# Written-out steps, a new order of the tail and a ring of seven buffers for x3 in a 16-image metaformer kernel

### What is the reference?

```python
# layer 0
x = x + L0_conv(_ln_c(x), w)          # depthwise 3x3, taps are sign(w)
t = tokens(x)
t = t + L0_ffn(_ln_t(t), ...)         # 4 experts, 96 -> 384 -> gelu -> 96,
                                      # top 2 gates weigh the experts' outputs
# layer 1
x = x + L1_conv(_ln_c(x))             # num / (d * norm), nan -> 1:
                                      #   s = box5(x); num = box20(s * s)
                                      #   d = box20(box5(x * x))   (box20 over the channels)
t = tokens(x)                         # this sum is "x3" in the kernel
t = t + L1_ffn(_ln_t(t), ...)         # "norm 4" is this _ln_t

def _L1_ffn_ref(x, W1, b1, W2, b2):
    h = bitlinear(x, W1, b1)          # sign(W - group mean), then + b
    h = gelu(h)
    return bitlinear(h, W2, b2)
# bitlinear ends with, for each of 5 groups of 3 images (the sixteenth image is in none, its rows are 0):
#   gamma = max(abs(group)); clip(group * 128 / (gamma + 1e-5), -128 + 1e-5, 128 - 1e-5)
```

### Which lines change?

x3 lives in a ring of seven buffers, image b in buffer b mod 7, and is read there both by norm 4 and by the output; x3k, x3kk and their copies are gone. Before it writes a slot GpSimd waits until the output that read it is done. All steps are written out. ScalarE applies the second half of norm 4 ahead of the weighing of segment 0. VectorE adds expert 1 behind the last taps. In the last step and in the tail many operations change place: the clips of hq begin in the last step, norm 3 of image 15 is applied by VectorE, the clips of the last two images of the last group go to GpSimd, window_ratio is split around other work, the denominators' channel windows come earlier on TensorE, and the last image's product is made half by half.

```diff
--- before.py
+++ after.py
@@ -133,6 +133,8 @@
 GATE_READ, GATE_X, GATE_DONE = 1, 3, 15
 
 X3_NUM, X3_DONE = 2, 4
+
+X3_SLOTS = 7
 
 
 
...
@@ -181,9 +183,7 @@
         minus_half = sb("minus_half", [TP, TILES])
 
         tok = [sb(f"tok{i}", [TP, TILES, CH]) for i in range(GROUP)]
-        x3 = [sb(f"x3_{i}", [TP, TILES, CH]) for i in range(GROUP)]
-        x3k = [sb(f"x3k{i}", [TP, TILES, CH]) for i in range(GROUP)]
-        x3kk = [sb(f"x3kk{i}", [TP, TILES, CH]) for i in range(GROUP)]
+        x3 = [sb(f"x3_{i}", [TP, TILES, CH]) for i in range(X3_SLOTS)]
 
...
@@ -402,14 +401,9 @@
 
             return aux[2] if not steady and n == -1 else aux[1]
 
-        def run_steps(eng, step, first=-1):
-
-            for n in range(first, 3 * GROUP - 1):
-                step(n, n % GROUP, n // GROUP, False)
-            with eng.Fori(2, GROUPS - 1) as g:
-                for j in range(GROUP - 1, 2 * GROUP - 1):
-                    step(g * GROUP + j, j % GROUP, g + j // GROUP, True)
-            for n in range(LAST - 1, IMAGES):
+        def run_steps(step, first=-1):
+
+            for n in range(first, IMAGES):
                 step(n, n % GROUP, n // GROUP, False)
 
         block = ctx.enter_context(nc.Block())
...
@@ -588,10 +582,10 @@
                                   fw2s[:, c, :], start=(c == 0), stop=(c == HCH - 1))
                 last.then_inc(y2p_ready, 1)
 
-            def last_out(src, banks, base):
+            def last_out(src, banks, clipped, base):
 
                 for c in range(HCH):
-                    pe.wait_ge(last_h2, base + c + 1)
+                    pe.wait_ge(clipped, base + c + 1)
                     for h in range(2):
                         for o, t in enumerate(range(*HALF[h])):
                             last = mm(banks[h][0:TP, o * CH:(o + 1) * CH], src[:, c, t * TP:(t + 1) * TP],
@@ -830,8 +824,8 @@
                     pe.wait_ge(ln_done[4], 2 * b + 2)
                     pe.wait_ge(gelu_done, n * CHUNKS + CHUNKS - 2)
                     to_channels(u2, 1, hp[0], u2T_ready)
-                    pe.wait_ge(bias_added, 2 * n + 2)
-                    to_channels(u2, 0, aux[1], u2T_ready)
+                    pe.wait_ge(y1_copied, 2 * HCH * d + 5)
+                    to_channels(u2, 0, aux[0], u2T_ready)
                 chunks(22, 23)
                 if doing_m and doing_a:
                     if doing_c:
@@ -853,11 +847,11 @@
                 copied = 2 * HCH * d
                 pe.wait_ge(y1_copied, copied)
                 pe.wait_ge(u2l_ready, 2 * d + 2)
+                pe.wait_ge(bias_added, 2 * b + 2)
                 for c, h, bank in last_hidden:
                     binary_hidden(c, h, bank)
                 pe.wait_ge(part_ready, SEGS * IMAGES)
-                last_out(hq, yp, 0)
-                spread_maxima(0, 128, GROUPS, aux[0][:, 384:512])
+                last_out(hq, yp, last_h2, 0)
                 pe.wait_ge(ln_done[3], b + 1)
                 pe.wait_ge(y1_copied, copied + 3)
                 window_rows(xn3, 0, aux[2], box, boxs_ready)
@@ -865,31 +859,33 @@
                 pe.wait_ge(sq_ready, b + 1)
                 pe.wait_ge(y1_copied, copied + 2 * HCH)
                 window_rows(sq3, 0, aux[1], boxn, boxq_ready)
+                spread_maxima(0, 128, GROUPS, aux[0][:, 384:512])
                 window_rows(sq3, 1, hp[2], boxn, boxq_ready)
+                pe.wait_ge(qs_ready, 2 * b + 1)
+                window_channels(qs, 0, 1, den_ready)
                 pe.wait_ge(s2_ready, 2 * b + 2)
+                pe.wait_ge(qs_ready, 2 * b + 2)
+                window_channels(qs, 1, 2, den_ready)
+                last_out(y1[0], last_banks[0], last_h2, HCH)
                 pe.wait_ge(gall_ready[0], GROUPS)
                 spread_maxima(1, TP, GROUPS - 1, aux[0][0:TP, 384:384 + TP])
-                last_out(y1[0], last_banks[0], HCH)
-                pe.wait_ge(s2_ready, 2 * b + 1)
-                pe.wait_ge(qs_ready, 2 * b + 1)
-                window_channels(qs, 0, 1, den_ready)
-                pe.wait_ge(qs_ready, 2 * b + 2)
-                window_channels(qs, 1, 2, den_ready)
-                pe.wait_ge(y2_ready, 2 * f + 1)
-                last_out(y1[1], last_banks[1], 2 * HCH)
                 pe.wait_ge(den_copied, 2 * b + 1)
                 window_channels(s2, 0, 1, num_ready)
                 pe.wait_ge(den_copied, 2 * b + 2)
                 window_channels(s2, 1, 2, num_ready)
+                pe.wait_ge(y2_ready, 2 * f + 2)
+                last_out(y1[1], last_banks[1], pool_h2, 0)
                 pe.wait_ge(gall_ready[1], GROUPS - 1)
                 pe.wait_ge(y2_ready, 2 * (f + 1) + 1)
-                last_out(y1[2], last_banks[2], 3 * HCH)
+                pe.wait_ge(pool_h2, 2 * HCH)
+                for h in range(2):
+                    binary_out(y1[2], h, last_banks[2][h])
                 spread_maxima(1, TP, GROUPS, aux[0][0:TP, 384:384 + TP])
 
             pe.wait_ge(warm_set, 1)
             keep_warm(7)
             pe.wait_ge(const_loaded, 16 * CONST_LOADS)
-            run_steps(pe, step)
+            run_steps(step)
             tail()
 
 
...
@@ -919,12 +915,14 @@
                                              gates[j][:, t * EXPERTS + e:t * EXPERTS + e + 1])
                     last.then_inc(part_ready, 1)
 
-                def chunks(first, end):
+                def chunks(first, end, between=None):
                     for k in range(first, end if doing_m else first):
                         if k + 3 < CHUNKS:
                             gelu(k + 3, n)
                         elif doing_a:
                             gelu(k + 3 - CHUNKS, a)
+                        if between:
+                            between()
                         if k % HCH == HCH - 1:
                             weigh(k // HCH)
 
...
@@ -975,7 +973,8 @@
                     for t in range(t0, t1):
                         last = nc.scalar.activation(dst[:, t, :], src[:, t, :], ACT.Identity, bias=shift[k][:, t:t + 1],
                                                     scale=rstd[k][:, t:t + 1])
-                    last.then_inc(ln_done[k], 1)
+                        if t + 1 in (HALF[0][1], TILES):
+                            last.then_inc(ln_done[k], 1)
 
                 chunks(0, 1)
                 if doing_a:
@@ -984,7 +983,7 @@
                 if doing_a:
                     pad(1, 2)
                 if doing_c:
-                    ln_apply(4, x3[sd], u2, d, 0, 4)
+                    ln_apply(4, x3[d % X3_SLOTS], u2, d, 0, 4)
                 if not steady and n == -1:
                     act.wait_ge(fw_loaded, 16 * FW_LOADS)
                     nc.scalar.copy(fw1h[CH:KROW, :], fb1_raw[CH:KROW, :]).then_inc(bias_high_ready, 1)
@@ -1001,9 +1000,10 @@
                     nc.scalar.copy(fw1h[0:CH, :], hp[2][0:CH, 0:HID])
                     nc.scalar.copy(fw1l[0:CH, :], hp[2][0:CH, 0:HID])
                     nc.scalar.copy(fw2s[:, :, :], yp[0][:, 0:HCH * CH].rearrange("p (k c) -> p k c", k=HCH)).then_inc(signs_copied, 1)
-                chunks(2, 3)
                 if doing_c:
-                    ln_apply(4, x3[sd], u2, d, 4, TILES)
+                    chunks(2, 3, lambda: ln_apply(4, x3[d % X3_SLOTS], u2, d, 4, TILES))
+                else:
+                    chunks(2, 3)
                 chunks(3, 4)
                 if doing_c:
                     high(u2h, 0, aux[0], u2T_ready, d, u2h_ready)
@@ -1041,18 +1041,7 @@
                 chunks(9, 10)
                 if doing_c and doing_m:
                     y1_copy(0, 1, 2)
-                if doing_b:
-                    for f in images_f:
-
-                        if steady or n >= 2 + 2 * GROUP:
-                            act.wait_ge(out_done[sd], g - 1 if j == 2 else g - 2)
-                        nc.scalar.copy(x3kk[sd][:, :, :], x3k[sd][:, :, :]).then_inc(x3_moved, 1)
                 chunks(10, 11)
-                if doing_c:
-                    for f in images_f:
-                        act.wait_ge(x3_moved, f + 1)
-                    act.wait_ge(x3_ready, d + 1)
-                    nc.scalar.copy(x3k[sd][:, :, :], x3[sd][:, :, :]).then_inc(x3_kept, 1)
                 chunks(11, 12)
                 if doing_b:
                     denominator(0, 1)
@@ -1099,7 +1088,7 @@
                         ln_apply(1, tok[sl], xn1, n + 2, *half)
                 if is_last(n, steady):
                     act.wait_ge(u2T_ready, 2 * b + 2)
-                    high(u2h, 0, aux[1], u2T_ready, b, u2h_ready)
+                    high(u2h, 0, aux[0], u2T_ready, b, u2h_ready)
                     high(u2h, 1, hp[0], u2T_ready, b, u2h_ready)
                 chunks(23, 24)
                 if is_last(n, steady):
...
@@ -1121,38 +1110,32 @@
                 for q, (c, h, bank) in enumerate(last_hidden):
                     act.wait_ge(y1p_ready, 2 * HCH * d + q + 1)
```

(116 more changed lines are left out.)

### What does the profiler show before the change?

How to read it: one execution, slowest core, us unless ns; L and a number is a source line. 1 busy time by engine, 2 the same in 40 slices (tenths; PEclk the granted TensorE clock), 3 DMA queues, 4 the chain that set the end, 5 groups by cost and what they waited for, 6 DMA issues and landing times.

```text
span 793.7 us, 17802 instructions
## 1 busy us (share of the span) xinstructions
PE 763.1 (96%) x6351; PEld 722.6 (91%) x6351; DVE 684.0 (86%) x1802; ACT 542.5 (68%) x1425; POOL 184.1 (23%) x170
## 2 busy tenths in 40 slices
PE   8999999999999999999999999999999999999893
PEld 4899989999999999999899999989999999999783
DVE  7878888989899888988989989878998989974877
ACT  2657586867679495776949677575876949567670
POOL 4221221313121311213132131212312132130123
PEclk9999999999999999999999999999999999999997
DMA  6000000000000000000000010000100000000004
GB/s 152 2 2 1 16 2 1 16 2 16 1 16 2 16 1 2 16 2 16 16 17 16 2 32 1 17 18 2 32 1 17 16 16 17 1 16 2 7 11 107
DMA packets 29594, 12.93 MB, mean 16 GB/s; under 512 B 28892, under 2 KB 29373, under 8 KB 29502
## 3 DMA queue, kind: packets, MB, share of 16 engines
q1 hardware_dynamic: 29502, 11.74, 6.1%
HBM read 6.92 MB, written 4.82 MB: 15 GB/s over the span
## 4 chain that ended last, share of the span: by engine, by line
PE 58%; DVE 22%; ACT 11%; issue 5%; POOL 1%; DMA 1%; DVEq 0%; ACTq 0%; POOLq 0%; SPq 0%
PE yp L621 18%; PE aux L587 6%; PE hp L525 6%; PE hp L526 5%; PE hp L527 5%; PE aux L548 4%; DVE conv L1214 4%; PE aux L542 4%; DVE ln_st L1165 3%; ACT xn L976 3%; ACT u L976 3%; ACT h L907 2%; DVE den L1346 2%; ACT part L918 2%; PE aux L516 2%
## 5 line engine op out<-in xcount | busy, mean ns | idle before, releaser
L621 PE MATMUL yp<-w2s,h 128*112 128x96 f32 x2688 | 324.1, 261 | 3.5 <-issue 2.0
L907 ACT ACTIVATE h<-hp 128x448 f32<-128x448 f32 (+1 forms) x384 | 193.4, 504 | 181.2 <-PE hp L527 177.7
L621 PEld LDWEIGHTS yp<-w2s,h 128*112 128x112 f32 x2688 | 304.8, 178 | 8.8 <-DVE ratio L1349 2.7
L1641 POOL TENSOR_TENSOR ln_rstd<-ln_var,minus_half 112x7 f32<-112x7 f32 x63 | 112.7, 1788 | 416.8 <-DVE ln_var L1184 416.8
L525 PE MATMUL hp<-uh,w1h 97*128 97x448 f32 (+1 forms) x384 | 163.5, 426 | 0.0
L526 PE MATMUL hp<-ul,w1h 97*128 97x448 f32 (+1 forms) x384 | 131.1, 341 | 0.0
L527 PE MATMUL hp<-uh,w1l 97*128 97x448 f32 (+1 forms) x384 | 130.7, 340 | 0.0
L1214 DVE SCALAR_TENSOR_TENSOR conv<-xpad,taps,conv 96x784 f32<-96x784 f32 x124 | 127.6, 1029 | 3.3
L918 ACT ACTIVATE part<-yp,gates 112x96 f32<-112x96 f32 x448 | 117.0, 350 | 0.4 <-PE yp L621 0.4
L1295 DVE TENSOR_TENSOR tok<-tok,part 112x384 f32<-112x384 f32 (+1 forms) x128 | 67.7, 529 | 38.5 <-ACT part L918 34.0
L527 PEld LDWEIGHTS hp<-uh,w1l 97*128 97x128 f32 x384 | 72.2, 188 | 3.2
(11 more groups left out here) (194 smaller groups left out, 1206.0 us busy)
## 6 DMA issues: line engine op xcount, KB each, us to landing
tok<-in_x_dram SPq DMA_DIRECT2D x16, 294.0 KB, 2.9
out_dram<-y SPq DMA_DIRECT2D x12, 294.0 KB, 2.9
out_dram<-u SPq DMA_DIRECT2D x2, 294.0 KB, 3.2
w_raw<-in_L_ffn_w_dram SPq DMA_DIRECT2D x1, 576.0 KB
w2s<-in_L_ffn_w_dram SPq DMA_DIRECT2D x1, 576.0 KB, 5.5
kst<-in_const_dram SPq DMA_DIRECT2D x1, 531.0 KB, 4.4
b_raw<-in_L_ffn_b_dram SPq DMA_DIRECT2D x21, 1.5 KB
out_dram<-x SPq DMA_DIRECT2D x1, 294.0 KB, 2.7
```

What stands on the lines that cost most here:

```text
L621: last = mm(yp[seg % 2][0:TP, i * CH:(i + 1) * CH], hbuf[k % 4][:, i * TP:(i + 1) * TP], w2s[:, e, c, :], start=(c == 0 and i == 0), stop= ...
L907: nc.scalar.activation(hbuf[k % 4][:, 0:wd], hp[k % 3][:, 0:wd], ACT.Gelu).then_inc(gelu_done, 1)
L1641: gp.tensor_tensor(rstd[k][:, :], var[k][:, :], minus_half[:, :], ALU.pow).then_inc(rstd_ready[k], once)
```

### How fast was the old version?

| | before |
|---|---|
| median of 3 runs | 797.09 us (795.58 to 799.99) |
| the profiled execution's own time | 795.5 us |
| its span | 793.7 us |
| mean granted TensorE clock | 0.989 of 2.4 GHz |
| TensorE busy | 763.1 us (96%) |
| VectorE busy | 684.0 us (86%) |
| ScalarE busy | 542.5 us (68%) |
| GpSimd busy | 184.1 us (23%) |
| chain that ended last | PE 58%, DVE 22%, ACT 11%, issue 5% |

### What did the forecast say?

The prediction took TensorE to set the pace in the steps; 0.2 (copies) + 3.0 (loop) + 1.0 + 1.5 + 2.1 (tail) = 7.8 us, from 797.1 to 789.3 us, range 784.5 to 794.0.

### Did it help?

The kernel now needs 2.4% less time.

The changed kernel takes 777.75 us (777.44 to 779.16), before 797.17 us on the same chip; the ratio is 0.976, 95% interval 0.9737 to 0.9782. That is 19.4 us less where 7.8 were forecast.

What follows compares the result with a forecast made beforehand.

Steps and rivals of the forecast that it cites:

- ScalarE's copies: In the images' steps: taking two copies of 112x672 per image off ScalarE gives 0 to 0.5 us in all.
- The ring of seven: x3's seven buffers: a slot is freed one step before it is written again, so no new wait.
- TensorE sets the pace in the steps: Images' steps, 450 to 500 us: TensorE busy 49.67 of 50.00 us, VectorE 45.47, ScalarE 35.20.
- What the steps gain: Images' steps: 0.2 us in the sum, from ScalarE's copies taken out.
- the busy share: Images' steps: TensorE busy 49.67 of 50.00 us at the full clock, read as setting the pace.
- The loop's edge: At the only backward branch: 2.0 us wait and 1.3 us clock loss, overlapping a little; 3.0 us gained by writing out.
- The tail: After the steps: 1.0 us for hq's clips, 1.5 for the denominators' windows, 2.1 for VectorE's lateness; 4.6 us.
- the earlier clips of hq: Tail's start: two of three pieces clipped before it, against TensorE's 2.8 us wait; credited 1.0 us.
- the denominators' windows: Tail: the denominators' window products on TensorE move into earlier idle time, 1.5 us.
- VectorE's lateness behind the last product: Tail's end: last group maximum starts 3.1 us after TensorE; about 1.0 us should remain, gaining 2.1 us.
- The way to be slower: Expert 1's sum 0.5 us late makes TensorE wait 0.5 us in 16 images, tail gives nothing: 802.1 us; slower 0.04.

### Why was the prediction wrong?

The kernel became 19.4 us faster (797.17 to 777.75 us), forecast were 7.8 us and a range that ended at 784.5 us. Below, the lead at a product is its start before the change less its start after it; where the lead grows, time was won.

- **ScalarE's copies: right.** It said that they are off the path, worth 0 to 0.5 us. With both copies put back into the changed kernel it took 778.5 us, the same within the interval, and TensorE started its products within 0.15 us of where it did without them. The ring of seven brought no wait on TensorE. That TensorE sets the pace in the steps, the reason it gave, held only up to the two waits of the next point.
- **What the steps gain: this step failed, and it is the main cause of the outcome.** It gave the steps 0.2 us, for the copies alone, as if nothing else there could be won, and it took the new place of expert 1 for a risk. The steps gained 7.9 us in the trace, by two changes of order: norm 4 applied ahead of the weighing on ScalarE (5.0 us of stalls gone ahead of the transposes of its result, u2) and expert 1 added behind the taps on VectorE (2.9 us gone ahead of the convolution's transposes). Put into the kernel before with the loop written out, they gave 9.4 us without the ring and with the old tail: that kernel took 784.25 us, 12.4 us less than before, and with the loop alone written out it took 793.55 us, 3.0 us less. Undone alone in the changed kernel, norm 4's order cost 7.0 us (784.73 us; 5.3 us between the fastest runs), with 5.4 us of stalls in its trace. Expert 1's order undone alone cost 7.8 us (785.54 us), with 6.6 us of stalls, more than twice its own 2.9: with the wait for the taps back, TensorE waits there for most of what norm 4 saves earlier.
- **Why the busy share misled.** The prediction took 49.67 busy us of 50 for a TensorE with almost nothing to be won. A record of a product on TensorE lasts 0.36 us, but its successor starts 0.20 us after it when nothing stalls. So of a stall of 0.48 us only 0.32 us shows as idle, and one below 0.16 us does not show at all. Starts, not busy time, carry it: 0.68 us from one product to the next before, 0.20 us after. The waits of the kernel before named both places, in the two lines at the end of this point, and the diff moved the weighing behind the one instruction named (L976 applies norm 4) and expert 1's sum behind the other (L1214 is a tap). In the Trainium skill, "Perfetto Trace Analysis", section "Tensor Engine Instruction (MATMUL, LD_WEIGHTS)", the end of a TensorE record is an estimate from the instruction's size; this trace agrees, with records that overlap by 0.16 us. Its section "Identifying the Most-Contended Engine" warns against the share of matmul time as a measure of what is left; here 49.44 busy us from 250 to 300 us before and 50.00 after stand beside a lead that grew by 1.0 us in that stretch, not by 0.56. The two lines, from TensorE's waits over the whole run before the change (us in total, times, longest us):

```profile
PE aux L516 <- ACT u L976: 2.9, 9, 0.3
...
PE aux L568 <- DVE conv L1214: 1.7, 5, 0.8
```

- **The loop's edge: right in kind, 3.0 us against 3.8.** The prediction took 2.0 us of wait and 1.3 us of half clock, and let them overlap. The products' starts show 2.1 us of wait and then 1.7 us of slow clock behind it, one after the other: a full 3.4 us at 1.2 GHz. The prediction had read the granted clock of 0.87 from 510 to 520 us, 1.3 us lost, and not the next five microseconds, with 0.92 and 0.4 us more (the line at the end of this point). With the loop alone written out the trace gained 3.8 us there and the median 3.0. By the Trainium skill, "TensorE: Matmul & The Clock Gate", section "What's actually happening", activity is what releases the slow clock and idleness brings it; the trace agrees, the clock fell after the wait of 2.0 us and stayed at 1.00 over the same products once the wait was gone.

```profile
520.00:525.00 5.00, 5.00 (x39) 4.80 (x39) 2.75 (x14) 3.61 (x11) 0.33 (x1) 0.92 0.01 4
```

- **The tail: right in its sum, 4.6 us against 4.4, with two terms off that cancel.** It gave 1.0 us for the earlier clips of hq (the hidden values of the image whose product opens the tail), 1.5 us for the denominators' windows and 2.1 us for VectorE's lateness behind the last product. The lead grew by 0.4 us to the first group scale (the maxima on VectorE were the longer way), by 2.0 us from there to the last product, and by 2.1 us from there to the last group maximum; the chain behind that stayed, with 0.3 us. This was read from the two traces alone; no run takes single moves of the tail apart. Only the last step and the tail together are bounded by a run: the kernel before with its loop written out and both changes of order, but the old last step and tail, took 784.25 us, 6.5 us more than the changed kernel.
- **The last step: left out.** The lead grows by 1.8 us there. TensorE had waited 1.1 us for y2 behind VectorE's norm 4 of the last image, and 0.5 us for a bias sum ahead of the transposes of u2; the change reads y2 first and transposes into another bank. No run isolates it. The two waits before the change:

```profile
PE aux L581 <- DVE y L1368: 1.1, 1, 1.1
...
PE aux L516 <- DVE tok L1314: 0.5, 1, 0.5
```

- **The way to be slower** (expert 1's sum late by 0.5 us, a wait of 0.5 us per image) had the sign wrong: ahead of the taps, that sum held VectorE up for 0.64 us of waiting and 0.56 us of work in front of four taps for which TensorE waited (read in the changed kernel with that sum put back ahead).

The terms of the trace, 7.9 + 3.8 + 1.8 + 4.4 and 0.3 behind the last maximum, make 18.2 us, beside a span shorter by 17.8 us; small losses elsewhere, such as twice 0.2 us ahead of the products of hq, take back 0.4. The medians differ by 19.4 us; executions differ by whether the granted clock is lowered in the first 110 us, which went with 2 us in one profiled execution and 3.7 us in another, so the last 1.6 us are not told apart from that.

### What carries over to other kernels?

When one engine is "full", list its waits by name and hold each against the diff: an instruction that the diff moves and that a wait names is a term of the sum, however small the wait looks. Read such a stall from the starts of the products on either side of it, since the records of pipelined products overlap and hide part of it, and multiply by the number of steps. Two such places in a row share their gain: removing the first only moves the wait to the second until that is early as well.

### What did the runs show of the hardware?

- One backward branch of a loop of three steps (some 1,180 matmuls) left TensorE without work for 2.1 us, and the clock at half for 3.4 us behind it; written out, the same code ran through with no gap, with 16,961 instructions in the profile against 17,802.
- In the tail GpSimd clipped six pieces of 128x784 in 5.01 us, 0.84 us each, beside VectorE's 0.56 us for one; at that rate it kept up with ScalarE's gelus, six in 5.15 us.
- A copy of 112x672 on ScalarE took 0.74 to 0.77 us and 25 of them in one kernel cost nothing measurable (778.5 us with them, 777.75 without); from 450 to 500 us ScalarE was busy for 35.00 us with them and 33.73 without.
